# A graph kernel with two layer norms: one statistics instruction per two tiles

### What does this kernel compute?

```python
def _layernorm(x, axis=-1, eps=1e-05):
    m = jnp.mean(x, axis=axis, keepdims=True)
    v = jnp.var(x, axis=axis, keepdims=True)
    return (x - m) / jnp.sqrt(v + eps)
...
    edge_index = jnp.stack([src, dst])
    deg = jnp.maximum(jax.ops.segment_sum(jnp.ones(dst.shape, jnp.float32), dst, num_segments=50000), 1.0)
    deg_isqrt = deg ** (-0.5)
    x = _layernorm(x + _L0_gnn_ref(x, deg_isqrt[:, None], L0_gnn_W, L0_gnn_b, src, dst), axis=-1)
    x = _layernorm(x + _L1_gnn_ref(x, edge_index, edge_attr_64, ...), axis=-1)
```

### Which lines change?

`bn_stats` yields six numbers a row: count, mean and sum of squared deviations of the even elements, then the same of the odd elements. Before, one instruction reads one tile, and the chain joins the even and the odd half. Afterwards one instruction reads two tiles, taking element d of tile t and then element d of tile t+1, so that the even elements are one row of a tile and the odd ones the other's; three numbers are kept for each row, and the chain takes mean and sum as they are. The instructions that lie beside the chain are dealt out over 12 places in place of 15.

```diff
--- before.py
+++ after.py
@@ -169,8 +169,8 @@
 
         NC = GT + 4 * PT
         FIRST, SECOND = GT, GT + 2 * PT
-        st_b = sb("st_b", [P, NC, 6])
-        tmp_b = sb("tmp_b", [P, 4, NC])
+        st_b = sb("st_b", [P, NC, 3])
+        tmp_b = sb("tmp_b", [P, NC])
         mean_b, var_b, mhalf_b = (sb(n, [P, NC]) for n in ("mean_b", "var_b", "mhalf_b"))
         shift_b, rstd_b = ([sb(f"{n}_b{q}", [P, NC]) for q in range(3)] for n in ("shift", "rstd"))
 
@@ -214,9 +214,8 @@
 
         class Norm:
             def __init__(self, name, n):
-                self.st = sb(name + "_st", [P, n, 6])
-                self.tmp = sb(name + "_tmp", [P, 4, n])
-                self.mean, self.var, self.mhalf = (sb(name + t, [P, n]) for t in ("_mean", "_var", "_mhalf"))
+                self.st = sb(name + "_st", [P, n, 3])
+                self.tmp, self.var, self.mhalf = (sb(name + t, [P, n]) for t in ("_tmp", "_var", "_mhalf"))
 
         cxs, cxd = view(1, CXS, "groups"), view(1, CXD, "groups")
         dkey, dind = view(1, CKEY, "rows"), view(1, CKEY, "rows")
@@ -239,6 +238,9 @@
 
 
         block = ctx.enter_context(nc.Block())
+
+        def row_stats(dest, at, z, t):
+            return nc.vector.bn_stats(dest[:, at + t:at + t + 2, :].rearrange("p t c -> p (t c)"), z[:, t:t + 2, :].rearrange("p t d -> p d t"))
 
         class Chain:
 
@@ -407,8 +409,8 @@
             def first_stat(k, at, t):
                 if t == 0:
                     v.wait_ge(sN["z1"], k + 1)
-                ins = nc.vector.bn_stats(st_b[:, FIRST + at * PT + t, :], nx[k % NX][:, t, :])
-                if t == PT - 1:
+                ins = row_stats(st_b, FIRST + at * PT, nx[k % NX], t)
+                if t == PT - 2:
                     ins.then_inc(s_stat, 1)
                     stats_done[0] += 1
 
@@ -419,18 +421,16 @@
             def second_stat(k, at, t):
                 if t == 0:
                     v.wait_ge(sN["z2"], k + 1)
-                ins = nc.vector.bn_stats(st_b[:, SECOND + at * PT + t, :], nh[k % NH][:, t, :])
-                if t == PT - 1:
+                ins = row_stats(st_b, SECOND + at * PT, nh[k % NH], t)
+                if t == PT - 2:
                     ins.then_inc(s_stat, 1)
                     stats_done[0] += 1
 
             def first_two(i):
                 if i in (0, 10):
                     first_sum(i // 10)
-                elif i < 20:
-                    for t in range(PT):
-                        if t == (i % 10) - 1:
-                            first_stat(i // 10, i // 10, t)
+                elif 1 <= i % 10 <= PT // 2:
+                    first_stat(i // 10, i // 10, 2 * (i % 10 - 1))
 
             v.wait_ge(s_pe0, 5)
             link(nc.vector.tensor_copy(tab[:, 0, :], bank[7][:, 0:HI]))
@@ -502,8 +502,8 @@
             def statistic_b(g, t):
                 if t == 0:
                     v.wait_ge(sB["z"], g + 1)
-                ins = nc.vector.bn_stats(st_b[:, t, :], bxd[:, g % NXD, t, :])
-                if t == GT - 1:
+                ins = row_stats(st_b, 0, bxd[:, g % NXD, :, :], t)
+                if t == GT - 2:
                     ins.then_inc(s_stat, 1)
                     stats_done[0] += 1
 
@@ -514,15 +514,10 @@
                 lo = 0 if edges else FIRST if firsts else SECOND
                 hi = SECOND + PT * len(seconds) if seconds else FIRST + PT * len(firsts) if firsts else GT
                 b, q = batch_no[s], batch_no[s] % 3
-                rstd, st, tmp = rstd_b[q][:, lo:hi], st_b[:, lo:hi, :], tmp_b
+                rstd, st, tmp = rstd_b[q][:, lo:hi], st_b[:, lo:hi, :], tmp_b[:, lo:hi]
                 v.wait_ge(s_stat, stats_done[0])
-                nc.vector.tensor_tensor(tmp[:, 0, lo:hi], st[:, :, 1], st[:, :, 4], ALU.add)
-                nc.vector.tensor_tensor(tmp[:, 1, lo:hi], st[:, :, 1], st[:, :, 4], ALU.subtract)
-                chain.link(nc.vector.tensor_tensor(tmp[:, 2, lo:hi], st[:, :, 2], st[:, :, 5], ALU.add), beside, 0)
-                nc.vector.tensor_scalar(mean_b[:, lo:hi], tmp[:, 0, lo:hi], 0.5, None, ALU.mult)
-                chain.link(nc.vector.scalar_tensor_tensor(tmp[:, 3, lo:hi], tmp[:, 1, lo:hi], D / 4.0, tmp[:, 1, lo:hi], ALU.mult, ALU.mult), beside, 1)
-                chain.link(nc.vector.tensor_tensor(tmp[:, 3, lo:hi], tmp[:, 3, lo:hi], tmp[:, 2, lo:hi], ALU.add), beside, 2)
-                chain.link(nc.vector.tensor_scalar(var_b[:, lo:hi], tmp[:, 3, lo:hi], 1.0 / D, EPS, ALU.mult, ALU.add), beside, 3)
+                chain.link(nc.vector.tensor_scalar(var_b[:, lo:hi], st[:, :, 2], 1.0 / D, EPS, ALU.mult, ALU.add), beside, 0)
+                nc.vector.tensor_scalar(mean_b[:, lo:hi], st[:, :, 1], -1.0, None, ALU.mult)
                 if b >= 3:
                     back = step_of[b - 3]
                     edges_, firsts_, seconds_ = batch_of(back)
@@ -532,14 +527,14 @@
                         v.wait_ge(sN["x1"], 2 * (firsts_[-1] + 1))
                     if seconds_:
                         v.wait_ge(sN["out"], seconds_[-1] + 1)
-                inv_sqrt(chain, rstd, var_b[:, lo:hi], mhalf_b[:, lo:hi], tmp[:, 0, lo:hi], beside, 4)
+                inv_sqrt(chain, rstd, var_b[:, lo:hi], mhalf_b[:, lo:hi], tmp, beside, 1)
                 if edges:
                     g = s - E0 - 3
                     chain.link(nc.vector.tensor_tensor(rstd_b[q][:, 0:GT], rstd_b[q][:, 0:GT], settled[:, g * GT:(g + 1) * GT],
-                                                       ALU.mult), beside, 14)
+                                                       ALU.mult), beside, 11)
                 else:
-                    beside(14)
-                nc.vector.scalar_tensor_tensor(shift_b[q][:, lo:hi], mean_b[:, lo:hi], -1.0, rstd, ALU.mult, ALU.mult).then_inc(s_norm, 1)
+                    beside(11)
+                nc.vector.tensor_tensor(shift_b[q][:, lo:hi], mean_b[:, lo:hi], rstd, ALU.mult).then_inc(s_norm, 1)
 
             def step_b(s):
                 g = s - E0
@@ -552,30 +547,27 @@
                         residual_b(g - 2)
                     if i == 6 and now:
                         first_sum(now[0])
-                    if 7 <= i < 7 + PT:
-                        if now:
-                            first_stat(now[0], 0, i - 7)
-                        elif i < 7 + GT and 0 <= g - 2 < G:
-                            statistic_b(g - 2, i - 7)
+                    if 7 <= i < 7 + PT // 2 and now:
+                        first_stat(now[0], 0, 2 * (i - 7))
+                    if i in ((7, 8) if not now else (11,)) and 0 <= g - 2 < G:
+                        for t in (2 * (i - 7),) if not now else range(0, GT, 2):
+                            statistic_b(g - 2, t)
 
                 if s in batch_no:
                     norm_batch_b(s, beside)
                 else:
-                    for i in range(15):
+                    for i in range(12):
                         beside(i)
-                if 0 <= g - 2 < G and now:
-                    for t in range(GT):
-                        statistic_b(g - 2, t)
                 for k in now[1:]:
                     first_sum(k)
-                    for t in range(PT):
+                    for t in range(0, PT, 2):
                         first_stat(k, 1, t)
                 if 0 <= g < G:
                     edge_weights(g)
                     select_b(g)
                 for a, k in enumerate(late):
                     second_sum(k)
-                    for t in range(PT):
+                    for t in range(0, PT, 2):
                         second_stat(k, a, t)
 
             for s in range(NS):
@@ -587,22 +579,13 @@
                                               row_first[:, 1:T][:, ::-1], 0.0, ALU.mult, ALU.add))
 
             def stats(nm, at, z, n):
-                for t in range(n):
-                    ins = nc.vector.bn_stats(nm.st[:, at + t, :], z[:, t, :])
+                for t in range(0, n, 2):
+                    ins = row_stats(nm.st, at, z, t)
                 return ins
 
-            def sums(nm, lo, hi, beside=lambda i: None):
-
-
-                tmp, st = nm.tmp, nm.st
-                nc.vector.tensor_tensor(tmp[:, 0, lo:hi], st[:, lo:hi, 1], st[:, lo:hi, 4], ALU.add)
-                nc.vector.tensor_tensor(tmp[:, 1, lo:hi], st[:, lo:hi, 1], st[:, lo:hi, 4], ALU.subtract)
-                chain.link(nc.vector.tensor_tensor(tmp[:, 2, lo:hi], st[:, lo:hi, 2], st[:, lo:hi, 5], ALU.add), beside, 0)
-                nc.vector.tensor_scalar(nm.mean[:, lo:hi], tmp[:, 0, lo:hi], 0.5, None, ALU.mult)
-                chain.link(nc.vector.scalar_tensor_tensor(tmp[:, 3, lo:hi], tmp[:, 1, lo:hi], D / 4.0, tmp[:, 1, lo:hi], ALU.mult, ALU.mult), beside, 1)
-                chain.link(nc.vector.tensor_tensor(tmp[:, 3, lo:hi], tmp[:, 3, lo:hi], tmp[:, 2, lo:hi], ALU.add), beside, 2)
-                chain.link(nc.vector.tensor_scalar(nm.var[:, lo:hi], tmp[:, 3, lo:hi], 1.0 / D, EPS, ALU.mult, ALU.add), beside, 3)
```

(6 more changed lines are left out.)

### What does the profiler show before the change?

How to read it: one execution, slowest core, us unless ns; L and a number is a source line. 1 busy time by engine, 2 the same in 40 slices (tenths; PEclk the granted TensorE clock), 3 DMA queues, 4 the chain that set the end, 5 groups by cost and what they waited for, 6 DMA issues and landing times. The chain is left out here.

```text
span 1424.1 us, 22542 instructions
## 1 busy us (share of the span) xinstructions
PE 982.7 (69%) x6015; PEld 791.5 (56%) x6015; DVE 1123.7 (79%) x4821; ACT 748.1 (53%) x1733; POOL 1037.8 (73%) x1011
## 2 busy tenths in 40 slices
PE   4474421456656656656666427999999999999991
PEld 1121421456545555545555325878788787887871
DVE  9999724689999999999999753687777778778772
ACT  0000543768888978978979422344444444444441
POOL 6777777777777777777777746377777777777745
PEclk9866665668878877877778557999999999999995
DMA  4533367777777788787877627455556555564510
GB/s 138 151 99 101 101 188 226 219 239 229 230 249 245 232 258 245 233 263 225 247 246 216 178 69 198 121 147 159 162 149 176 145 163 162 153 170 146 168 65 30
DMA packets 245885, 254.21 MB, mean 179 GB/s; under 512 B 58227, under 2 KB 163536, under 8 KB 245759
## 3 DMA queue, kind: packets, MB, share of 16 engines
q1 hardware_dynamic: 213759, 203.08, 46.5%
q0 software_dynamic: 32000, 49.69, 12.7%
HBM read 164.43 MB, written 91.23 MB: 180 GB/s over the span
## 5 line engine op out<-in xcount | busy, mean ns | idle before, releaser
L1267 POOL DMA_INDIRECT out_dram<-room,idx_out x200 | 203.1, 1015 | 92.4 <-issue 63.0
L1220 POOL DMA_INDIRECT tabs<-node_tab,idx_src x200 | 221.9, 1110 | 60.9 <-issue 60.6
L704 ACT ACTIVATE room<-room,shift_b,rstd_b 128x128 f32<-128x128 f32 x392 | 155.9, 482 | 205.6 <-DVE shift_b L542 205.5
L1220 POOL DMA_INDIRECT room<-x_tab,idx_x x200 | 191.8, 959 | 98.2 <-issue 59.1
L1220 POOL DMA_INDIRECT room<-in_x_dram,idx_dst x200 | 215.6, 1078 | 61.0 <-issue 60.7
L1220 POOL DMA_INDIRECT room<-in_x_dram,idx_src x200 | 202.9, 1014 | 68.0 <-issue 60.7
L820 PE MATMUL bank<-ident,room 128*128 128x128 f32 x800 | 146.5, 339 | 118.8 <-ACT room L704 90.9
L913 PE MATMUL bank<-room 128*128 128x128 f32 x400 | 84.0, 376 | 179.5 <-issue 172.8
L820 PEld LDWEIGHTS bank<-ident,room 128*128 128x128 f32 x800 | 122.5, 178 | 128.2 <-ACT room L704 92.4
L913 PEld LDWEIGHTS bank<-room 128*128 128x128 f32 x400 | 72.3, 271 | 188.7 <-issue 183.3
L726 ACT ACTIVATE room<-room,shift_b,rstd_b 128x128 f32<-128x128 f32 x392 | 155.6, 484 | 0.0
(11 more groups left out here) (220 smaller groups left out, 2667.9 us busy)
## 6 DMA issues: line engine op xcount, KB each, us to landing
x_tab<-room SPq DMA_DIRECT2D x147, 256.0 KB, 4.7
room<-key_rows SPq DMA_DIRECT2D x100, 256.0 KB, 5.2
room<-first_rows SPq DMA_DIRECT2D x100, 256.0 KB, 5.5
room<-in_x_dram SPq DMA_DIRECT2D x97, 256.0 KB, 4.1
out_dram<-room SPq DMA_DIRECT2D x97, 256.0 KB, 2.7
src_feat<-room SPq DMA_DIRECT2D x50, 256.0 KB, 2.4
room<-src_feat SPq DMA_DIRECT2D x50, 256.0 KB, 6.3
room<-x_tab SPq DMA_DIRECT2D x50, 256.0 KB, 2.8
```

Of the source, the lines that this page charges most:

```text
L704: ins = nc.scalar.activation(nx[k % NX][:, t, :], nx[k % NX][:, t, :], ACT.Identity, bias=shift_b[q][:, c:c + 1], scale=rstd_b[q][:, c:c + 1])
L1220: nc.gpsimd.indirect_dma_start(dest, None, table, bass.IndirectOffsetOnAxis(ap=idx[:, at:at + 1], axis=0)).then_inc(s_done, 16)
L1267: nc.gpsimd.indirect_dma_start(out[:, :], bass.IndirectOffsetOnAxis(ap=idx_out[:, at:at + 1], axis=0), dout[:, g % NOUT, t, :], None, boun ...
```

### What were the times without the change?

| what | value |
|---|---|
| time, median of 3 runs | 1427.9 us (1426.34 to 1428.12) |
| time of the profiled execution | 1425.81 us |
| its span in the trace | 1424.1 us |
| PE busy | 982.7 us (69%) |
| DVE busy | 1123.7 us (79%), 4821 instructions |
| ACT busy | 748.1 us (53%) |
| POOL busy | 1037.8 us (73%) |

### What was predicted before the run?

VectorE was taken to bound the middle stage, outlasting GpSimd: 84 us added by the jump, less 30 for dropped instructions and perhaps 18 hidden in idle time, net about 36 us slower: 1464 us, range 1418 to 1484.

### Did it help?

Run time went down by 0.6%.

The changed kernel takes 1419.0 us (1413.34 to 1421.41, 7 runs) against 1426.3 us (1424.7 to 1428.12, 7 runs): ratio 0.994, 95% interval 0.9927 to 0.9953. It is about 7 us faster, where 36 us slower was forecast.

What follows compares the result with a forecast made beforehand.

Steps and rivals of the forecast that it cites:

- The price of the jump: Middle stage statistics: about one extra ns per element, a pair some 0.6 us, 0.19 more; 440 pairs add about 84 us.
- a free jump: Middle stage statistics: without a jump cost a pair takes about 0.34 us; a step sheds 1.2 us of VectorE work.
- Where that figure came from: Norm chain's reads: 1.75 ns a column at 24 bytes against 0.65 contiguous, taken as one extra ns per element.
- The work removed: Norm chains: five dropped instructions, 0.1 to 0.2 us each, return about 0.6 us in 50 steps, 30 us.
- What bounds the stage: Middle stage: VectorE, busy 192 of 200 us, limits; GpSimd's 400 gathers, about 560 us with pauses, are second.
- The other side: Middle stage: jump free, GpSimd hides nearly all of 1.2 us a step, about 1421 us; faster by over 0.2%: chance 0.31.

### Why was the prediction wrong?

The main cause of the measured outcome: in the middle stage the changed kernel is paced by GpSimd, whose 400 indirect gathers follow one another with nothing but their issue between them. VectorE lost 83 us of work and the kernel only 7 us. Of the 83, 46 us lie in the middle stage, and 38 of these became waiting: VectorE waits 45 us for gathered table rows where it waited 7. What did show is the shortening of the gathers themselves, from 437.5 to 430.2 us for all 400, since three sums of VectorE in each step now run at other moments of a gather.

**The price of the jump: wrong, and the step that failed.** The prediction took about one extra ns an element for a read that jumps 512 bytes at every element, so 0.6 us for a pair of tiles and 84 us in all. The instruction took 422 ns, and 417 ns when its two tiles were read one after the other: the jump costs 5 ns. In a run an instruction costs 0.34 us, the price that the prediction gave to a free jump, against 0.41 us for two of the old ones. The Trainium skill (Advanced Engine Details and Errata, SBUF Cachelines) says that an access which goes to another 16-byte line each time pays a penalty. These runs show none worth the name for a statistics instruction in fp32, and the measurement decides.

**Where that figure came from: a misread row.** It was the slope of small chain instructions that read at a stride of 24 bytes, 1.75 ns a column against 0.65. Those have two strided inputs, which took 200 to 208 ns at 28 columns against 180 to 188 for two contiguous ones. An instruction with one input took 178 ns strided and 179 contiguous. The extra belonged to two strided inputs at once, and the statistics instruction has one.

**The work removed: right in kind, small in size.** Five instructions a chain were put at 30 us. Putting five like them back, with no other work beside them, added 63 us of busy time, some 38 of it in the middle stage. Nothing of it showed in the time, which was 1411 us with them and 1419 without.

**What bounds the stage: seen, but given the second place.** The prediction named VectorE, 96% busy, as the limit and the gathers as a second one. Before the change the two were close together: of the 122 us that GpSimd sat idle before the 400 gathers all but 0.6 were its own issue, and VectorE waited only 7.3 us for their rows. With 86 of the 400 gathers left out the old kernel took 1416.8 us, only 9 less, and the changed one 1374.5. So the change is worth 42 us where GpSimd does not set the pace, some 0.8 us a step where the free jump was to bring 1.2.

**The other side was right.** The way named for it (the jump is free, GpSimd keeps nearly all of it from showing, about 1421 us) is what happened, at 1419. What it lacked was why anything shows at all. A gather takes 0.94 us alone; when one of VectorE's sums of 512 or 1024 columns was running 0.15 us after its start, it ended some 0.82 us after that sum. A sum of 1024 columns that starts 0.1 us into a gather so costs 1.2 us, and one that starts 0.3 us in almost nothing. Before, such sums cost the 400 gathers 59.1 us, after 49.7: the first long sum of a node pair costs 21.9 us less and the edge group's sum of 512 columns 15.1 us more. The Trainium skill (SBUF — State Buffer, Who interferes with whom) states that a VectorE instruction with two inputs in SBUF contends with a GpSimd instruction that reads SBUF; the trace agrees in that gathers beside such sums took up to 2.17 us in place of 0.94, but it does not show what a gather reads at that moment.

That the gain is luck of timing is seen when the jump alone is taken away: this makes the instruction 5 ns faster, and the kernel took 1424.9 us, nearly the time before, with gathers of 440.3 us. With the two long sums cut to 64 columns the changed kernel took 1371.4 us and the old one 1369.6, which is 48 and 56 us less than with the sums whole, and no gain was left. This pair does not settle the cause alone, because VectorE then waits for ScalarE (73.0 and 34.2 us) and hardly for gathered rows.

What stays open: what a gather does 0.15 us after its start that a running sum holds up. The rule that the overlaps give, to have no such sum running at that moment, was not tried on purpose.

### What carries over to other kernels?

An engine whose instructions follow each other with only their own issue between them may be the limit of a stage, even when another engine is busier. Whether it is, the others' waits tell: VectorE waited 45 us for the gathers of the changed kernel, and none once the long sums were cut, although the gathers' chain was as unbroken there. Ask who waits for whom before pricing the busier engine's work. Work saved beside such a limit pays only through what it does to the limiting engine's instructions, here by luck of their timing, so a gain of half a per cent may come from a shift and not from the saving. A price read from one instruction is good for another only if the number of streams is the same.

### What did the runs show of the hardware that was not expected?

- A statistics instruction over 256 fp32 elements takes 422 ns with a jump of 512 bytes at each element and 417 ns without.
- An indirect gather of GpSimd takes 0.94 us alone. When a VectorE sum of two SBUF inputs was running 0.15 us after its start, it ended 0.81 to 0.82 us after that sum, in 87 of 93 cases of the changed kernel (up to 2.17 us with a sum of 1.22). Over a stage of 400 gathers the excess is 47 to 62 us in the four kernels that keep the gathers and the sums whole.
- It goes the other way too: a one-input VectorE instruction over 28 fp32 columns that began some 0.36 us before the end of a gather ended with it in 37 of 37 cases of the changed kernel, and the row's mean is 356 ns in place of 179.
- Adding 63 us of VectorE work did not make the kernel slower (1411.3 us against 1419.0), as the gathers then summed to 424.5 us in place of 430.2.
